# The feed forward's row normalisation made on VectorE instead of ScalarE, and matmuls of zeros early on TensorE

### Which function is being tuned?

```python
def _layer(x, wqkv, qs, ksc, wo, lg, lb, w1, b1, w2, b2):
    h = shift_token(x)
    qkv = h @ wqkv
    ...
    q = l2norm(q) * qs
    k = l2norm(k) * ksc
    q, k = rotary_xpos(q, k)
    o = local_attention(q, k, v)
    ...
    x = x + o @ wo
    h = shift_token(x)
    mu = h.mean(-1, keepdims=True)
    var = h.var(-1, keepdims=True)
    h = (h - mu) / jnp.sqrt(var + 1e-05) * lg + lb
    h = h @ w1 + b1
    a, g = jnp.split(h, 2, axis=-1)
    h = a * jax.nn.gelu(g, approximate=False)
    x = x + h @ w2 + b2
    return x
...
x = L0_attn_x
x = x + 0.5 * _L0_ffn_ref(_layernorm(x, axis=-1), ...)
x = x + _L0_attn_ref(_layernorm(x, axis=-1), L0_attn_Wk, L0_attn_Wq, L0_attn_Wv)
x = x + 0.5 * _L0_ffn_ref(_layernorm(x, axis=-1), ...)
return x
```

### Which lines change?

`norm_rows` moves from ScalarE to VectorE, as one `tensor_scalar` (subtract the mean, multiply by the reciprocal root) for each tile; its 16 calls leave ScalarE's list and enter VectorE's. The negated mean on VectorE (`RNM`) and its product with the reciprocal root on GpSimd are no longer made. TensorE's list gets six new calls of `keep_warm` (27 matmuls of 512 columns of zeros in all), and `fold_b1` a matmul of zeros of 504 columns behind each of its first five matmuls (10 in all for two layers).

```diff
-    RNM = sb("RNM", [GT])
-    RSB = sb("RSB", [2, GT])
+    RRS = sb("RRS", [GT])
...
         def fold_b1(l):
             b = BANK["B1", l]
+            on.wait_ge(zeroed, 1)
...
                 ins = pe.matmul(PS[0:HS[j], b, n:n + 1], raw_w1[:, l, col:col + HS[j]], COLS[:, l, 7:8], start=True,
                                 stop=True)
+                if n < 5:
+                    pe.matmul(PS[:, b, 8:512], ZEROS[:, 0:128], ZEROS[:, 0:504], start=True, stop=True)
             ins.then_inc(b1_mm, 1)
...
         project(0, 1, Q)
+        keep_warm("Q0", 1, 6)
         project(1, 0, Q)
...
         fold_b1(0)
         fold_b1(1)
         turn_ln(2)
+        keep_warm("TQ0", 0, 5)
         turn(0, 0, Q)
...
         turn(0, 1, Q)
+        keep_warm("S2", 0, 5)
         scores(0, 1)
         project(2, 0, Q)
         project(2, 0, K)
+        keep_warm("V0", 1, 2)
         project(1, 0, V)
...
         turn(1, 0, K)
+        keep_warm("S0", 1, 3)
         scores(1, 0)
         turn_p(0, 1)
+        keep_warm("TK1", 1, 6)
         turn(1, 1, K)
...
         def rows_aggregate(u):
-            on.wait_ge(row_var, 2 * u)
+            on.wait_ge(row_var, u)
+            on.wait_ge(rows_normed, u)
...
         def rows_eps(u):
             on.wait_ge(dve_set, 1)
             on.wait_ge(row_mean, GT * (u + 1))
-            on.wait_ge(row_biased, u)
+            on.wait_ge(rstd, u)
             dve.tensor_reduce(RVE[:], RMV[:, :, 1:3], AX.X, ALU.add).then_inc(row_var, 1)
-            dve.tensor_reduce(RNM[:], RMV[:, :, 0:1], AX.X, ALU.add, negate=True).then_inc(row_var, 1)
+
+        def norm_rows(u):
+            b = BANK["YR", u]
+            on.wait_ge(down_mm, u)
+            on.wait_ge(y_turned, closed(u - 1) if u else 0)
+            on.wait_ge(back_turned, u)
+            on.wait_ge(row_mean, GT * (u + 1))
+            on.wait_ge(rstd, u + 1)
+            for i in range(GT):
+                ins = dve.tensor_scalar(NORMED[:, 128 * i:128 * i + 128], PS[:, b, 128 * i:128 * i + 128], RMV[:, i, 0:1],
+                                        RRS[:, i:i + 1], ALU.subtract, ALU.mult)
+            ins.then_inc(rows_normed, 1)
...
         y_next(13)
+        norm_rows(14)
         rest_of_hn(14)
...
-        def norm_rows(u):
-            b = BANK["YR", u]
...
-            on.wait_ge(rstd, u + 1)
-            on.wait_ge(row_biased, u + 1)
-            for i in range(GT):
-                ins = act.activation(NORMED[:, 128 * i:128 * i + 128], PS[:, b, 128 * i:128 * i + 128], ACT.Identity,
-                                     bias=RSB[:, 1, i:i + 1], scale=RSB[:, 0, i:i + 1])
-            ins.then_inc(rows_normed, 1)
...
         def row_rstd(u):
             on.wait_ge(dve_set, 1)
-            on.wait_ge(row_var, 2 * (u + 1))
+            on.wait_ge(row_var, u + 1)
             on.wait_ge(rows_normed, u)
-            pool.tensor_tensor(RSB[:, 0, :], RVE[:], NHALF[:, 0:GT], ALU.pow).then_inc(rstd, 1)
-            on.wait_ge(rstd, u + 1)
-            pool.tensor_tensor(RSB[:, 1, :], RSB[:, 0, :], RNM[:], ALU.mult).then_inc(row_biased, 1)
+            pool.tensor_tensor(RRS[:], RVE[:], NHALF[:, 0:GT], ALU.pow).then_inc(rstd, 1)
```

More of the change, by code:

```diff
@@ L288, in build_program @@
     p_scaled, v_zero = sem("p_scaled"), sem("v_zero")
-    rstd, row_biased, hn_lo, ln_rstd = sem("rstd"), sem("row_biased"), sem("hn_lo"), sem("ln_rstd")
+    rstd, hn_lo, ln_rstd = sem("rstd"), sem("hn_lo"), sem("ln_rstd")
     a_rstd, a_hl, a_ql = sem("a_rstd"), sem("a_hl"), sem("a_ql")
@@ L1537, in _ @@
         sum_squares(3, 1, K)
+        norm_rows(0)
         sum_squares(3, 0, Q)
@@ L1563, in _ @@
         row_max(3, 0)
+        norm_rows(1)
         row_inverse(2, 2)
@@ L1594, in _ @@
         row_max(4, 0)
+        norm_rows(2)
         row_inverse(3, 3)
@@ L1621, in _ @@
         rotate_sin(5, 1, K)
+        norm_rows(3)
         rotate_cos(5, 1, K)
@@ L1666, in _ @@
         rotate_cos(7, 0, Q)
+        norm_rows(4)
         rotate_sin(7, 1, K)
@@ L1684, in _ @@
         y_next(4)
+        norm_rows(5)
         rest_of_hn(5)
@@ L1707, in _ @@
         a_stats(1)
+        norm_rows(6)
         a_rest_q(0)
@@ L1735, in _ @@
         a_copy_near(3)
+        norm_rows(7)
         x_next(6)
@@ L1822, in _ @@
         row_inverse(9, 3)
+        norm_rows(8)
         sum_squares(10, 0, Q)
@@ L1849, in _ @@
         y_next(8)
+        norm_rows(9)
         rotate_cos(11, 0, Q)
@@ L1900, in _ @@
         row_max(12, 0)
+        norm_rows(10)
         row_max(12, 1)
@@ L1930, in _ @@
         row_inverse(12, 3)
+        norm_rows(11)
         row_max(13, 2)
@@ L1958, in _ @@
         y_next(11)
+        norm_rows(12)
         row_max(14, 0)
@@ L1991, in _ @@
         x_next(12)
+        norm_rows(13)
         row_max(15, 2)
@@ L2015, in _ @@
         y_next(14)
+        norm_rows(15)
         rest_of_hn(15)
@@ L2278, in _ @@
         high_qkv(1, V)
-        norm_rows(0)
         copy_o(1, 0)
@@ L2303, in _ @@
         exp_rows(2, 3)
-        norm_rows(1)
         exp_rows(3, 0)
@@ L2332, in _ @@
         exp_rows(3, 3)
-        norm_rows(2)
         split_y(5)
@@ L2362, in _ @@
         split_y(6)
-        norm_rows(3)
         copy_p(4, 2)
@@ L2405, in _ @@
         square(7, 1, K)
-        norm_rows(4)
         copy_o(5, 0)
@@ L2424, in _ @@
         copy_v(7, 0)
-        norm_rows(5)
         copy_k(7, 0)
@@ L2442, in _ @@
         copy_p(7, 1)
-        norm_rows(6)
         a_copy(0, Q)
@@ L2465, in _ @@
         split_y(8)
-        norm_rows(7)
         split_hn(7)
@@ L2532, in _ @@
         square(10, 0, K)
-        norm_rows(8)
         copy_p(9, 0)
@@ L2555, in _ @@
         square(11, 0, Q)
-        norm_rows(9)
         copy_q(10, 0)
@@ L2604, in _ @@
         copy_v(12, 0)
-        norm_rows(10)
         copy_p(11, 2)
@@ L2635, in _ @@
         exp_rows(13, 1)
-        norm_rows(11)
         square(14, 0, K)
@@ L2664, in _ @@
         copy_q(14, 0)
-        norm_rows(12)
         split_y(15)
@@ L2695, in _ @@
         exp_rows(15, 1)
-        norm_rows(13)
         copy_p(14, 1)
@@ L2714, in _ @@
         copy_o(15, 1)
-        norm_rows(14)
         split_hn(14)
@@ L2719, in _ @@
         gelu(14, 2)
-        norm_rows(15)
         split_hn(15)
```

### What does the profiler show before the change?

How to read it: one execution, slowest core, us unless ns; L and a number is a source line. 1 busy time by engine, 2 the same in 40 slices (tenths; PEclk the granted TensorE clock), 3 DMA queues, 4 the chain that set the end, 5 groups by cost and what they waited for, 6 DMA issues and landing times.

```text
span 378.9 us, 10703 instructions; the slowest of 8 cores (377.2 to 380.2 us)
## 1 busy us (share of the span) xinstructions
PE 349.2 (92%) x3818; PEld 286.1 (76%) x3819; DVE 283.8 (75%) x712; ACT 329.4 (87%) x1022; POOL 274.1 (72%) x340
## 2 busy tenths in 40 slices
PE   6688799989999999999999999999999999989865
PEld 2366677868788878889878788888788788677755
DVE  3899868968488968497999947799968578773453
ACT  4658999999999999799798889989999998999621
POOL 3899999999758895942358775699999857696200
PEclk9969999999999999999999999999999999999986
DMA  6911113101012011110003010030011012030001
GB/s 166 312 40 44 30 29 99 30 1 29 18 28 57 3 31 29 29 30 1 2 0 72 3 29 3 2 82 4 3 29 43 3 29 58 1 86 16 2 0 42
DMA packets 9188, 14.36 MB, mean 38 GB/s; under 512 B 1328, under 2 KB 4016, under 8 KB 9136
## 3 DMA queue, kind: packets, MB, share of 16 engines
q1 hardware_dynamic: 9136, 13.69, 14.5%
HBM read 5.30 MB, written 0.52 MB: 15 GB/s over the span
## 4 chain that ended last, share of the span: by engine, by line
PE 39%; ACT 31%; DVE 11%; issue 8%; POOL 7%; DMA 2%; SPq 1%; ACTq 0%; DVEq 0%; POOLq 0%
ACT P L2103 13%; PE PS L535 5%; PE PS L548 4%; PE PS L520 3%; PE PS L605 3%; ACT SQ L2060 3%; DVE SS L1271 3%; POOL P L2781 2%; PE PS L584 2%; PE PS L486 2%; PE PS L510 2%; PE PS L466 2%; ACT PT L2110 2%; ACT L2030 2%; POOL T L2749 2%
## 5 line engine op out<-in xcount | busy, mean ns | idle before, releaser
L2103 ACT ACTIVATE P<-PS,MX 128x128 f32<-128x128 f32 x256 | 94.2, 439 | 0.7 <-DVE MX L1305 0.5
L2749 POOL TENSOR_TENSOR T<-T,SIN 128x512 f32<-128x512 f32 x64 | 82.3, 1291 | 12.9 <-DVE SIN L1289 7.3
L2781 POOL TENSOR_TENSOR P<-P,RI 128x512 f32<-128x512 f32 x64 | 66.4, 1046 | 19.6 <-DVE RI L1311 19.5
L2103 ACT ACTIVATION_READ_ACCUMULATOR P<-PS,MX 128x1 f32 x256 | 69.1, 278 | 0.0
L2771 POOL TENSOR_TENSOR T<-T,RN 128x512 f32<-128x512 f32 x64 | 66.3, 1054 | 1.0
L1305 DVE TENSOR_REDUCE MX<-PS 128x4 f32<-128x512 f32 x64 | 43.0, 681 | 18.2 <-PE PS L510 18.0
L466 PE MATMUL PS<-WH,YH 128*128 128x512 f32 x96 | 44.7, 466 | 5.9 <-POOL YL L2742 3.0
L1289 DVE TENSOR_TENSOR SIN<-PS,TAB 128x512 f32<-128x512 f32 x64 | 43.2, 681 | 5.4 <-ACT SQ L2060 2.6
L2060 ACT ACTIVATE SQ<-PS 128x512 f32<-128x512 f32 x64 | 42.1, 679 | 5.6 <-PE PS L468 4.4
L1271 DVE TENSOR_REDUCE SS<-SQ 128x8 f32<-128x512 f32 x64 | 42.4, 675 | 5.8 <-ACT SQ L2060 5.7
L1279 DVE TENSOR_TENSOR T<-PS,TAB 128x512 f32<-128x512 f32 x64 | 43.0, 678 | 1.6 <-PE PS L486 0.8
(11 more groups left out here) (132 smaller groups left out, 835.4 us busy)
## 6 DMA issues: line engine op xcount, KB each, us to landing
VP<-VP SPq DMA_DIRECT2D x60, 128.0 KB, 2.3
ROWS<-in_L_ffn_wqkv_dram SPq DMA_DIRECT2D x3, 256.0 KB, 6.7
ROWS<-in_table_dram SPq DMA_DIRECT2D x2, 384.0 KB, 9.5
ROWS<-in_L_ffn_wqkv_dram SPq DMA_DIRECT2D x1, 768.0 KB, 11.2
ROWS<-in_w_dram SPq DMA_DIRECT2D x1, 682.0 KB, 11.9
X<-in_L_attn_x_dram SPq DMA_DIRECT2D x4, 128.0 KB, 7.3
WO<-in_wo_dram SPq DMA_DIRECT2D x1, 512.0 KB, 10.6
out_dram<-X SPq DMA_DIRECT2D x4, 128.0 KB, 1.8
```

The source lines that it names most:

```text
L2103: ins = act.activation(P[:, g, p, :], PS[:, b, 128 * p:128 * p + 128], ACT.Exp, bias=MX[:, g, p:p + 1], accum_out=SM[:, g, p:p + 1])
L2749: pool.tensor_tensor(T1[:, k, :], T1[:, k, :], SIN[:, x, :], ALU.add).then_inc(added[x], 1)
L2781: pool.tensor_tensor(P[:, g], P[:, g], RI[:, g, :].unsqueeze(2).broadcast_to([128, NPAIR, 128]), ALU.mult).then_inc(p_scaled, 1)
```

### How long did it take before?

| | us |
|---|---|
| median of 3 runs | 382.13 (381.78 to 382.46) |
| the profiled execution's own time | 382.67 |
| its span on the page | 378.9 |
| spans of the 8 cores | 377.2 to 380.2 |

### What was predicted before the run?

Where the norm acts, ScalarE and TensorE were taken to bound the kernel together. 382.1 less 2 (ScalarE's relief) and 0.4 (pairs at the end), early part 0, gave 379.7 us, range 376.8 to 382.8 in 8 of 10 cases.

### What happened to the run time?

The edit hardly moved the run time (-0.21%).

The changed kernel takes 381.49 us (median of 20 runs) where the kernel before takes 382.39 in the same rounds: ratio 0.9979, 95% interval 0.9969 to 0.9989, so 0.8 us less (0.4 to 1.2). On a second chip it was 0.9984 (0.9973 to 0.9995). Executions in which one die was disturbed are left out of every ratio and mean here, hence the odd counts. The profiled execution took 381.72 us; its spans are 377.7 to 379.9 us.

A forecast was written before the change was run, and what follows sets the result against it.

The forecast's parts named there:

- ScalarE's relief is worth 0.15 us in each of 14 chunks, 2 us: Middle chunks: 13.7 us less busy time on ScalarE yields only about 2 us, as TensorE becomes the limit at once.
- VectorE's new work fits in its free 8 us of each 50 and costs nothing: Middle of the kernel: about 10 to 13 us more work on VectorE fits in its idle time; no loss counted.
- The other side named: VectorE in order: waiting `norm_rows` delays row maxima and squares, 0.25 us in 16 chunks, 384 us; slower by over 0.2%: 0.21.
- The early zeros sum to 0: Before about 45 us: matmuls 1.5 us shorter by clock, turns delayed about 2 us, VectorE and GpSimd busy; net 0.
- The two parts don't touch each other: Not stated in the prediction, which estimated the norm's move and the zeros separately, with no term for both together.
- Two pairs at the end save 0.2 us each: At the end, where a single chain runs: two pairs of activations of 0.81 us each lose 0.2 us, 0.4 us.

### Why was the prediction right in direction and wrong in size?

It forecast 379.7 us, 2.4 us less; measured was 0.8 us less. The main cause of so small a gain: VectorE had no room for the norm in the middle of the kernel, and lost there what ScalarE won elsewhere. With the norm moved alone, without any new zeros, the time was 0.9995 of before. Cut at `turn_rows` of chunks 7, 11 and 15, that kernel's cores won 0.9 us until chunk 7, lost 1.6 between chunks 7 and 11 and won 0.9 between 11 and 15. That the whole change was faster all the same was luck: its gain lies outside the cores' spans, where the forecast had nothing (last paragraph of this section).

- *ScalarE's relief is worth 0.15 us in each of 14 chunks, 2 us.* In size about right: 0.9 and 0.9 us in the two stretches where it counted, net of what VectorE lost there. It did not come evenly: at chunk 7 ScalarE only waited longer for TensorE, 1.45 instead of 0.62 us.
- *VectorE's new work fits in its free 8 us of each 50 and costs nothing.* This is the step that failed: it was put at nothing and measured 1.6 us. The 8 free us were read from 250 to 300 us and taken for the whole middle. From 187 to 215 us VectorE was busy 27.36 of 28 us in the kernel before, so the pair of operations of chunk 7, 0.65 us, filled its row, and the chain of waits, which had 9 to 23% on VectorE there, then had 80 to 85%. The pair stood ahead of the updates of X that TensorE's next projection waited for. With the norm of chunks 7, 8 and 9 alone put back on ScalarE the kernel took 0.9954 of before's time instead of 0.9979, and the stretch from chunk 7 to 11 took 116.4 us instead of 117.8. With the operations made nearly free at the same place (8 columns instead of two tiles of 128) it took 116.3. The wait was followed in the traces for chunk 7, which held 0.74 us of the loss; for chunks 8 and 9 the same run shows that they cost 0.64 us together, not through which wait.
- *The other side named: `norm_rows` holds up VectorE's row because it waits for the root or the down projection.* It holds the row up, but by its own length and not by waits: with the operations nearly free and the same waits (3.9 us in all, in both kernels) the stretch from chunk 7 to 11 lost only 0.1 us.
- *The early zeros sum to 0.* Inside the spans they do: the early ones alone left the cores' mean span at 378.38 us against 378.41. The clock rose from 0.64 and 0.50 to 1.00 between 24 and 28 us while VectorE and GpSimd were the busy ones, as forecast. By the time they gave 0.5 us (0.9987, with an interval of 0.9973 to 1.0000 that touches 1), and all the new zeros together, without the norm, 0.7 us (0.9982, 0.9969 to 0.9996).
- *The two parts don't touch each other.* Unsaid, and false. From the first to the second turned chunk the cores took 15.0 us with the zeros alone, 15.0 with the norm alone and 15.8 with both. The four later calls of zeros delay the first turned rows by 0.35 us, and with the norm of chunk 0 on VectorE as well a clamp of 32 columns there falls behind the start of a GpSimd operation and takes 0.90 us. It took 0.48 with the zeros alone and 0.20 with the later zeros left out, so it holds 0.4 to 0.7 of the 0.8 us. The Trainium skill, SBUF — State Buffer, section "SBUF: two separate sides", says that VectorE in a mode that uses two ports and GpSimd take a shared pair of ports as an exclusive lock for the whole instruction, whichever starts first. The trace agrees: on every core the clamp ended 0.04 us after GpSimd's operation.
- *Two pairs at the end save 0.2 us each.* The last pair took 0.73 instead of 0.81 us, so 0.08, where 0.2 was forecast.

Where the measured gain is: not in the spans. On one chip and in the same rounds the slowest core's span was 379.95 us after and 379.78 before, and the time outside it 1.79 against 2.45 us. What goes with it is the fetching of instructions: in the kernel before every core still began to fetch 8 to 32 KB of them 1.3 us or more after its last instruction, in the changed kernel no core did. With the zeros alone the late packets of one queue were gone and with the norm alone those of the other, and in both kernels the time outside stayed at 2.18 and 2.45 us. That the fetch itself is what lengthens the time is not shown by a run of its own. The forecast had no term outside the spans.

### What carries over to other kernels?

Before work is moved to an engine with slack, read that engine's busy time in the short stretch where the work will stand, and not over 50 us or the span: VectorE was busy 75% of the span and 98% from 187 to 215 us. The chain of waits of the old kernel is not enough, as it ran through other engines there until the work came. In most chunks no stretch shows a loss from the same pair of operations, and in three others it cost 1.4 of the 1.6 us lost, so move such work chunk by chunk. In kernels whose lists are fixed, cut each core's trace at the same pieces and compare the stretches: in the middle of this kernel they agree to 0.2 us over the cores, and they show a loss of 1.6 and gains of 1.8 us that the time, with an interval of half a microsecond to either side, shows as nothing. And set a mean of many spans beside the one profiled execution before a difference of half a microsecond in the head is believed. Where the time and the slowest span don't move together, look for DMA packets behind the last instruction.

### What did the runs show of the hardware?

- One operation of 128x32 on VectorE, SBUF to SBUF, took 0.20, 0.47 and 0.90 us at the same place in three kernels, according to where in a GpSimd operation it fell: it started 1.1, 0.83 and 0.18 us after the start of one, and ended 0.04 us after that one's end, on all 8 cores of every kernel traced. On the slowest core of the changed kernel its lengths go from 0.17 to 1.29 us over the run.
- The tail (from `turn_rows` of chunk 15 to the end) is mostly near 15.2 or near 16.2 us long, and this goes with the granted clock of the last matmuls. Two cores of the changed kernel in one execution (windows of TensorE: busy, clock, DMA share, GB/s), the one with a tail of 16.2 us and the one with 15.2:

```profile
370.00:374.00 4.00, 4.00 (x20) 0.50 0.11 33
```

```profile
370.00:374.00 4.00, 3.46 (x15) 0.71 0.00 0
```

- Both had the same pieces left to do. In the 5 us before that window TensorE had been busy 1.89 us on the first core and 2.65 on the second. In most profiled executions the slowest of the eight cores has a long tail, so this 1 us is in most times above.
- The time outside the spans was tight (1.74 to 1.84 us) in some kernels and loose (1.89 to 3.37) in before. In the loose one each of the 8 cores fetched a packet of instructions that started 1.3 to 2.3 us after its last instruction, in the tight ones none did.
